# Constant matmuls on TensorE inside the normalizations and the top-32 search of a four-layer transformer kernel

## What was changed

TensorE gets matmuls of two constants (a bf16 identity by a bf16 mask of 512 columns) into a PSUM bank that nobody reads. A new semaphore, pulse, is raised by DVE between its instructions, and TensorE waits for it before each burst: in every normalization six pulse waits and three waits on the semaphores that are there already (22 matmuls), and in the top-32 search four matmuls at once and four after each of six pulses (28 matmuls).

```diff
+        pulse = sem("pulse")
...
+        def idle_matmuls(bank, count):
+
+            for _ in range(count):
+                nc.tensor.matmul(bank, identb[:, :], maskb[:, :, :].rearrange("p t n -> p (t n)"), start=True, stop=True)
+
         def norm_dve(dve, own, c, src, dst, rms, eps, affine):
             g = nc.vector
             for t in range(TILES):
                 own.inc(g.bn_stats(stats[:, t, :], src[:, t, :]))
+                if t % 4 == 1:
+                    dve.sem_inc(pulse, 1)
             own.wait(dve)
             for t in range(TILES):
                 own.inc(g.bn_aggr(mv[:, t, :], stats[:, t, :]))
+                if t % 8 == 1:
+                    dve.sem_inc(pulse, 1)
             own.wait(dve)
...
         def norm_pe(pe, c, dst):
+            for k in range(6):
+                c["pulse"] += 1
+                pe.wait_ge(pulse, c["pulse"])
+                idle_matmuls(bank7[:, :], 3 if k < 4 else 2)
+            pe.wait_ge(dve_out, c["dve_out"] + 1)
+            idle_matmuls(bank7[:, :], 2)
+            pe.wait_ge(act_out, c["act_out"] + 1)
+            idle_matmuls(bank7[:, :], 3)
+            pe.wait_ge(dve_out, c["dve_out"] + 2)
+            idle_matmuls(bank7[:, :], 1)
             for t in range(TILES):
                 q = t // 4
                 if t % 4 == 0 and q % 2:
...
             ins.then_inc(pe_out, 1)
+            idle_matmuls(ring[:, 5, :], 4)
+            for k in range(6):
+                c["pulse"] += 1
+                pe.wait_ge(pulse, c["pulse"])
+                idle_matmuls(ring[:, 5, :], 4)
             pe.wait_ge(dve_out, c["dve_out"] + 2)
             for t in range(TPB):
                 nc.tensor.transpose(bank7[:, t * P:(t + 1) * P], slot[:, t * P:(t + 1) * P], ident)
...
             for r in range(L2K // 8):
+                dve.sem_inc(pulse, 1)
                 step(g.max(top8[:, :], cur))
                 step(g.match_replace(out=nxt, in_to_replace=top8[:, :], in_values=cur, imm_value=-1.0))
                 cur, nxt = nxt, (cur1 if nxt is cur0 else cur0)
             taken = nxt
+            dve.sem_inc(pulse, 1)
             step(g.tensor_scalar(taken, cur, 0.0, None, ALU.is_lt))
             step(g.tensor_tensor_scan(cum, col_ones(), taken, 0.0, ALU.mult, ALU.add))
+            dve.sem_inc(pulse, 1)
             step(g.tensor_tensor(cum, cum, taken, ALU.mult))
```

More of the change, by code:

```diff
@@ L891, in new_counts @@
         def new_counts():
-            return dict(dve_out=0, act_out=0, pe_out=0, fence=0)
+            return dict(dve_out=0, act_out=0, pe_out=0, fence=0, pulse=0)
         def bcast(v, width):
```

## The computation

```python
def _layernorm(x, axis=-1, eps=1e-05):
    m = jnp.mean(x, axis=axis, keepdims=True)
    v = jnp.var(x, axis=axis, keepdims=True)
    return (x - m) / jnp.sqrt(v + eps)

def _L2_ffn_ref(x, Wg, bg, w1, b1, w2, b2, w3, b3):
    K = 32
    B, S, D = x.shape
    E, _, O = w1.shape
    logits = jnp.einsum('bsd,de->bse', x, Wg) + bg
    probs = jax.nn.softmax(logits, axis=-2)
    pv = jnp.transpose(probs, (0, 2, 1))
    vals, idx = jax.lax.top_k(pv, K)
    bidx = jnp.arange(B)[:, None, None]
    tok = x[bidx, idx]
    ...
    h = jax.nn.relu(jnp.einsum('bekd,edo->beko', tok, w1) + b1b)
    h = jax.nn.relu(jnp.einsum('bekd,edo->beko', h, w2) + b2b)
    h = jnp.einsum('bekd,edo->beko', h, w3) + b3b
    out = h * vals[..., None]
    outputs = jnp.zeros((B, S, O), x.dtype).at[bidx, idx].add(out)
    return outputs

    xn = _layernorm(x, axis=-1)
    x = x + _L2_attn_ref(xn, ...) + _L2_ffn_ref(xn, ...)
```

## The kernel as it stood

| quantity | from the trace | value |
|---|---|---|
| TensorE (PE) busy | share of the span | 942.9 us, 74% |
| DVE busy | share of the span | 759.0 us, 60% |
| granted clock 712:716, 720:724, 724:728, 728:732, 732:736 us | windows | 1.00, 0.50, 0.50, 0.71, 1.00 |
| granted clock 588:592, 592:596, 596:600, 600:604 us | windows | 1.00, 1.00, 0.65, 0.50 |
| PE busy in 592:596 and 596:600 us | windows | 0 and 0 |
| granted clock 660:664, 664:668, 668:672 us | windows | 0.50, 0.82, 1.00 |
| granted clock 832:836, 836:840 us (attention after its projections) | windows | 0.91, 0.51 |
| granted clock 12:60 us (first normalization and routing) | windows | 1.00 throughout |
| DVE in one sequence of the gather | timeline | 1.47 + 1.29 us |
| 32 bf16 matmuls of 128 columns at clock 0.50, from 837.35 us | timeline | 3.60 us |

### One profiled run, no edit

How to read it: one execution, slowest core, us unless ns; L and a number is a source line. 1 busy time by engine, 2 the same in 40 slices (tenths; PEclk the granted TensorE clock), 3 DMA queues, 4 the chain that set the end, 5 groups by cost and what they waited for, 6 DMA issues and landing times. The chain is left out here.

```text
span 1271.9 us, 25962 instructions
## 1 busy us (share of the span) xinstructions
PE 942.9 (74%) x9190; PEld 691.9 (54%) x9190; DVE 759.0 (60%) x1807; ACT 604.4 (48%) x989; POOL 412.4 (32%) x625
## 2 busy tenths in 40 slices
PE   2499997815999989602998689679996699963590
PEld 1456656714666659602677577546653466532490
DVE  4589973465767734225424544568995689953250
ACT  1168883412666743302024254438886488861130
POOL 1346511443566315570000000044440344402425
PEclk9989997955999989856559799869999799995695
DMA  9000002240000003213000000000000000000122
GB/s 359 16 14 15 10 2 58 75 157 1 23 22 13 17 18 89 68 52 155 0 1 1 0 0 0 1 1 2 2 3 1 1 2 2 3 1 13 57 58 69
DMA packets 39043, 43.84 MB, mean 34 GB/s; under 512 B 5152, under 2 KB 35616, under 8 KB 38432
## 3 DMA queue, kind: packets, MB, share of 16 engines
q1 hardware_dynamic: 21744, 28.14, 6.3%
q0 software_dynamic: 4096, 8.40, 2.1%
q10 hardware_dynamic: 13104, 5.97, 1.6%
HBM read 28.73 MB, written 13.76 MB: 33 GB/s over the span
## 5 line engine op out<-in xcount | busy, mean ns | idle before, releaser
L838 ACT ACTIVATE work<-ring 128x1024 f32<-128x1024 f32 (+1 forms) x256 | 249.1, 973 | 80.6 <-PE ring L580 50.1
L734 DVE TENSOR_REDUCE mrow<-ring 128x4 f32<-128x1024 f32 x192 | 233.5, 1219 | 34.4 <-PE ring L548 34.4
L454 POOL CAST Z<-work 128x512 bf16<-128x512 f32 (+1 forms) x120 | 80.5, 671 | 165.0 <-DVE work L429 91.3
L608 PE MATMUL bank<-work,Vaug 128*32 128x256 f32 (+1 forms) x2048 | 132.1, 371 | 1.9 <-DVE work L755 1.5
L382 PE MATMUL ring<-common,xn 128*128 128x128 f32 x64 | 14.2, 413 | 110.6 <-ACT xn L358 110.6
L530 PE MATMUL ring<-identb,Z 128*128 128x128 bf16 x1024 | 76.3, 235 | 17.7 <-DVE Z L451 17.4
L827 ACT ACTIVATE work<-bank 128x512 bf16<-128x512 bf16 x128 | 76.4, 597 | 15.0 <-PE bank L567 14.6
L530 PEld LDWEIGHTS ring<-identb,Z 128*128 128x128 bf16 x1024 | 66.2, 106 | 29.3 <-DVE Z L451 19.4
L608 PEld LDWEIGHTS bank<-work,Vaug 128*32 128x32 f32 x2048 | 64.2, 109 | 32.2 <-issue 3.6
L382 PEld LDWEIGHTS ring<-common,xn 128*128 128x128 f32 x64 | 12.9, 223 | 111.1 <-issue 111.1
L457 POOL MEMSET Z<- 128x64 bf16 x28 | 4.6, 166 | 179.5 <-PE bank L567 179.5
(11 more groups left out here) (314 smaller groups left out, 2209.4 us busy)
## 6 DMA issues: line engine op xcount, KB each, us to landing
work<-sorted_in SPq DMA_DIRECT2D x91, 64.0 KB, 1.8
sorted_out<-work ACTq DMA_DIRECT2D x91, 64.0 KB, 1.6
region_b<-in_pack SPq DMA_DIRECT2D x1, 4747.5 KB, 14.0
region_a<-in_pack SPq DMA_DIRECT2D x1, 4242.0 KB, 13.3
region_a<-in_pack SPq DMA_DIRECT2D x1, 3598.0 KB, 14.1
region_b<-in_pack SPq DMA_DIRECT2D x1, 3332.5 KB, 21.6
sorted_in<-z SPq DMA_DIRECT2D x2, 1024.0 KB, 17.6
out<-x SPq DMA_DIRECT2D x1, 1024.0 KB, 6.2
```

The lines of the kernel that those rows point to most:

```text
L454: return g.tensor_copy(dst, src.unsqueeze(2).to_broadcast([P, R, count, HD]))
L608: ins = nc.tensor.matmul(bank6[32 * j:32 * j + 32, g * SEQ + from_q:(g + 1) * SEQ], Vaug[:, b % 2, t, 32 * head:32 * head + 32], PT[:, PT_ ...
L734: g.tensor_reduce(mrow[:, p, :], ring[:, s:s + 2, :].rearrange("p h (t n) -> p (h t) n", t=2), AX_X, ALU.max).then_inc(red_done, 1)
L838: g.activation(PT[:, PT_SLOT[p], :].rearrange("p (h n) -> p h n", h=2)[:, :, 0:width], ring[:, s:s + 2, 0:width], ACT.Exp, scale=SC).then_ ...
```

## A guess before measuring

DVE and ACT were taken to bound the idle stretches, TensorE's halved clock the work behind. Gather -27, normalizations -15, costs +3 make -39, about 1234 us; weighed with the gather falling back, 1238 us, range 1224 to 1260 us.

## Measured

Run time went down by 3.1%.

The changed kernel took 1235.47 us (median of 4 runs, 1229.74 to 1258.21) against 1272.9 us before (1271.68 to 1273.95). The ratio is 0.9694, with a 95% interval of 0.9656 to 0.9732: about 39 us faster, at 1234 us. The executions of the changed kernel fall into two groups: 1229.74, 1232.29, 1234.87 and 1238.66 us, and one of 1258.21 us. Which stage makes the difference between the groups is the subject of the experiments.

What follows compares the result with a forecast made beforehand.

Steps and rivals of the forecast that it cites:

- weighted value: Whole kernel: 1238 us, from about 1234 us with the gather at full clock, weighed with the case in which it falls back.
- 27 us for the gather: Gather behind the top-32 search: at full clock eight sequences save 3.4 us each, 27 us.
- chance of 0.75: Gather: chance that it stays at full clock once it comes in so, turning 27 us into 20 us.
- six times 2.5 to 3.5 us: Six of seven normalizations: 1 to 1.5 us saved on transposes and 1.5 to 2 us behind, in each.
- about 15 us for the normalizations, less 3 us of costs: Normalizations and what follows save about 15 us in all; 48 semaphore increments on DVE cost 2 to 3 us.
- The price of the gather: Gather: a half-clock sequence costs 3.56 us wide plus 3.41 us one-column matmuls, about 6.9 us; about 3.4 us at full.
- once it comes in so: Gather: it stays at full clock if it starts at full clock, chance 0.75, though held at half while busy before.
- first of the seven normalizations has full clock already: First normalization: already at full clock, so only six of seven were counted for a gain.
- The costs: 48 increments on DVE's chain at 0.05 us, 2 to 3 us; a normalization's 22 constant matmuls, 4.8 us, fit into 8.77 us.
- strongest way to slower: Normalizations and search: bursts don't hold the clock, transposes delayed about 1 us and 2 us, kernel near 1283 us; slower: 0.07.
- Attention: Attention: a wait of some 4 us after the projections lets the clock fall again, so nothing is gained beyond.

## Review

### Why the prediction was right in its sum and wrong in its reason

The main cause of the measured outcome is that the eight sequences of the gather behind the top-32 search run at full TensorE clock in most executions, 3.50 us each in place of 6.83: 8 x 3.33 = 26.6 us of the 39. The profiles show it stage by stage: from the normalization ahead of the top-32 block to the next one the kernel before took 137.0 us; with constant matmuls in the search alone it was 110.2 us, with them in the normalizations alone 110.4 us, and with the whole change and 11 more constant matmuls behind the search 109.4 us. The one profile of the changed kernel itself is of its execution at 1258.21 us, with 136.7 us there, so for its faster ones the gather at full clock is inferred from their times. The rest, about 12 us, was gained outside the gather, most of it in and behind the normalizations. But what brings the gather to full clock is in good part the moment at which it begins, not that TensorE was kept busy: the kernel before, with no constant matmul and only two needless DVE comparisons (1.4 us) ahead of the gather, took 1250.24 us in place of 1271.36.

- The time. Forecast 1238 us and, with the gather at full clock, 1234; measured 1235.47. The 1238 was called a weighted value, but with 27 us for the gather at a chance of 0.75 (20 us) the sum is 1241; and six times 2.5 to 3.5 us make 15 to 21 us for the normalizations, of which the lower end was taken. The terms "27 us for the gather" and "about 15 us for the normalizations, less 3 us of costs" measured 26.6 and about 12 us (39 less 26.6). The second agrees less well than it looks: outside the gather the profiled execution of the changed kernel was shorter by 15.5 us, with 0.2 to 4.8 us for the stretch behind each normalization, while matmuls in the normalizations alone gained about 8.5 us there (1272.31 - 1237.16 - 26.6).
- The price of the gather. The forecast took a half-clock sequence, 3.56 us of wide and 3.41 us of one-column matmuls, and halved it, with DVE's 2.8 us as the floor. The profiles with a full-clock gather show 1.96 + 1.84 us, overlapping to 3.50 us: TensorE still sets the pace.
- The step that failed: that the gather stays at full clock "once it comes in so", with the bursts in the search as what brings it in so. The profiled execution of the changed kernel held the clock through the search, lost it in the 2.4 us of idleness behind it, and ran the gather at half; with matmuls in the normalizations alone the clock fell in the search, rose 3.1 us into the gather's first wide matmuls, and the kernel took 1237.16 us; with that gather delayed by 1.4 us it took 1264.33 us. With bursts in the search alone the clock fell in the search too, rose again within the bursts, and then stayed at full through the same 2.4 us of idleness. Which moment works shows in the time since the clock fell. The two profiled gathers that began at half clock and rose did so 13.66 us after the fall (590.26 to 603.92 us with matmuls in the normalizations alone, 596.88 to 610.54 us in the kernel before with the delay of 1.4 us), and their first wide matmul had begun 10.6 and 9.5 us after it. Where the clock did not rise, it had begun 0.7 us (the changed kernel), 8.1 us (the kernel before), 9.0 us (the change without its matmuls), 10.9 us (the kernel before with a delay of 2.9 us, in its execution at 1275.85 us) and 12.2 us (matmuls in the normalizations alone, with the delay of 1.4 us) after the fall. A sequence at half clock lasts 6.83 us each time, and none of the seven later ones lifted the clock in any of these five profiles. That the moment counts is shown by the two delays; which moments work is read off seven profiles afterwards and was not forecast.
- The Trainium skill, "TensorE: Matmul & The Clock Gate", in its part 1 on the HAM clock gate, says that the activity window that decides on the clock is free-running and doesn't restart with the kernel, so that the point of the change varies from run to run. By that rule a shift of the gather alone can switch its clock; the runs agree, with 21 us won and 27 us lost by a delay of 1.4 us.
- The chance of 0.75 that the gather keeps full clock. Four executions of five of the changed kernel had it by their times. That the chance and the total fit is luck, as the reason behind them was another: one kernel can land on either side from one execution to the next (1230 to 1239 or 1258 us).
- That the first of the seven normalizations has full clock already, so that nothing was counted for it, was wrong. The windows of the kernel before say 1.00 from 12 to 60 us, but this normalization's 16 transposes took 3.64 us from 24.56 us on, as long as those at half clock elsewhere. After the change they took 1.09 us for each eight. Durations show the clock there, the column doesn't. The stretch up to the second normalization fell from 251.8 to 248.2 us, but the bursts can't be credited with all of that: without any in the normalizations (bursts in the search alone) it was 247.8 us, and with them (and the gather delayed) 251.2 us. The router's matmuls behind the transposes make most of the difference, 7.01 us before and 5.08 us after, 4.53 and 7.01 us in these two: it depends on where in them the clock rises.
- The costs. The 48 increments without any matmul cost 1.7 us (0.4 to 3.6) against 2 to 3 forecast; that is 0.04 us each, where 0.05 us had been assumed without a row. The constant matmuls did not delay the transposes, which began 8.0 us after the first statistics in the normalization behind the top-32 block, before (712.85 to 720.90 us) and after (708.68 to 716.65 us). Half clock under them was short: in the last normalization they began at 1128.7 us and the clock was at half from 1129.2 to 1132.6 us. The forecast's strongest way to slower, bursts that stay at half clock throughout and end near 1283 us (its terms add up to 1284 or 1285), was seen in no profile.
- Attention. The forecast that the clock falls again in the wait behind the projections, so that nothing is gained beyond, was right about the fall: in the fifth normalization's attention it fell at 825.4 us, within an idle stretch of 4.65 us.

What stays open: why an execution of the changed kernel takes one side or the other, and whether its four faster ones held the clock into the gather or regained it in the first burst, since none of them was profiled. Nor do the runs say what spreads these four over 9 us (1229.74 to 1238.66 us).

### What to carry to other kernels

Before crediting matmuls that keep TensorE warm, try a short delay in front of the stage that gained, without the matmuls: here a delay of 1.4 us alone won 21 us, and on another version lost 27. This gather, a loop in which wide and one-column matmuls alternate every 6.83 us, stayed at half clock for 55 us although TensorE was never idle, and such a stage is what to look for in the windows. The safest start for it here was to leave no pause between the stretch at full clock and the loop, as the version with 11 more constant matmuls did; its four executions lie at 1228 to 1235 us, which is too few to prove it. Where two halves of a change are each tried alone and their gains sum to far more than the whole (28 + 35 against 39 us), suspect that they share one switch.

### What the runs showed of the hardware

- A busy TensorE was not enough for full clock: in the kernel before the gather had it busy for 4.00 of 4.00 us at a granted clock of 0.50, window after window from 608 to 660 us, and the clock rose only at 665.4 us, in the expert layers behind it.
- Once at full clock, the same gather kept it to its end in all four profiles that had it (1.00 in every window up to there), with 16 one-column matmuls per sequence in it.
- The same pause did not always end alike. One of 2.9 us in the search left the clock at 1.00 in two profiles (the changed kernel, and the one with 11 more constant matmuls) and was followed by a fall, 1.6 us after it was over, with the search's bursts alone. One of 2.4 us behind the search saw a fall at 600.1 us in the changed kernel and none with the search's bursts alone.
- The clock column of a profile can read 1.00 until its first change, while the durations are those of half clock (16 transposes in 3.64 us at a listed 1.00).
